# First attention of a two-layer block: score products in 32-row groups of the TensorE array

### What does this kernel compute?

```python
kv = c @ W_kv + b_kv                       # c: 4 x 77 x 256
k, v = split(kv per head)                  # 16 heads, 16 dimensions each
qh = layernorm(x) as (B, 16, 1024, 16)      # no projection of q
logits = einsum('bhqd,bhkd->bhqk', qh, k) / sqrt(16)
attn = softmax(logits, axis=-1)
values = einsum('bhqk,bhkd->bhqd', attn, v)
x = x + tanh(g_xattn[0]) * (values @ W_o + b_o)
```

### What was edited?

`G0` holds, in place of eight heads of 77 keys for each chunk of 128 rows, two heads for each group of 32 rows (154 columns). A score product now takes 32 rows of the transposed x and of `G0` and gives one pair of heads; 8 pairs times 3 parts are 24 products of 154 columns. Pairs whose rows lie in the first three row groups are issued in turn into three banks (`three_groups`); the pairs of the fourth group follow (`fourth_group`). The banks hold 4, 6 and 6 heads, in an order of their own. The x transposes of this attention now stand between the two, and the transposes of probabilities behind both. In the setup, four GpSimd operations make `G0`, where there were 14 on GpSimd and 2 on VectorE. The second attention keeps its work and its order.

```diff
-        G0 = view(region_b, 0, [2, B, C, (H // C) * SK], F16)
+        G0 = view(region_b, 0, [2, B, C, 2 * SK], F16)
...
-            def k_spread_lo(engine, b):
+            def k_spread(pool, part, done):
 
                 for c in range(C):
-                    engine.tensor_tensor(
-                        G0[:, 1, b, c, :].rearrange("p (h k) -> p h k", k=SK),
-                        kT0[:, 1, c, b * SK:(b + 1) * SK].unsqueeze(1).to_broadcast([P, H // C, SK]),
-                        mask16.unsqueeze(2).to_broadcast([P, H // C, SK]), ALU.mult).then_inc(s_g0l, 1)
+                    nc.gpsimd.tensor_tensor(
+                        G0[:, part, :, c, :].rearrange("p b (h k) -> p b h k", k=SK),
+                        kT0[:, part, c, :].rearrange("p (b k) -> p b k", k=SK).unsqueeze(2).to_broadcast([P, B, 2, SK]),
+                        mask16.unsqueeze(1).unsqueeze(3).to_broadcast([P, B, 2, SK]), ALU.mult).then_inc(done, 1)
...
                     if b in (B - 3, B - 2):
                         early(b + 3 - B)
-                    if b == B - 2:
-                        dve.wait_ge(s_kl, 1)
-                        k_spread_lo(nc.vector, B - 1)
...
-                    def scores(t, par, b, batch):
-                        wait(pe, exp_done, H * (t - 1) + HEADS_UP_TO[b + 1])
-                        for bank, o0, o1, c, g0 in pieces:
...
                     def step(s, par, b1, b2):
                         odd = 1 - par
                         if ok(s + 1):
                             pe.wait_ge(xlo_done, s + 2)
-                            scores(s + 1, odd, 0, b1)
-                            scores(s + 1, odd, 1, b1)
+                            before_x(s + 1, odd, b1)
+                        if layer == 0:
+                            transpose_x(s, par)
+                        if ok(s + 1):
+                            before_p(s + 1, odd, b1)
                         if ok(s - 1):
                             t = s - 1
                             pe.wait_ge(nrm_done, t + 1)
...
                         if ok(s + 1):
-                            scores(s + 1, odd, 2, b1)
...
+                            before_pv(s + 1, odd, b1)
+                        if layer != 0:
+                            transpose_x(s, par)
...
+        HEADS_OF_BANK0 = (4, 6, 6)
+        PAIRS_OF_BANK0 = ((2, 6), (0, 4, 3), (1, 5, 7))
+        HEAD_AT0 = [2 * n + k for pairs_of in PAIRS_OF_BANK0 for n in pairs_of for k in range(2)]
+
+        def scores0(pe, pS, sc_done, exp_done):
+
+            products = ((0, 0), (1, 0), (0, 1))
+
+            def product(par, batch, b, place, part):
+                n = PAIRS_OF_BANK0[b][place]
+                rows, c = slice(32 * (n % 4), 32 * (n % 4) + 32), n // 4
+                px, pg = products[part]
+                return nc.tensor.matmul(pS[:, b, place * 2 * SK:(place + 1) * 2 * SK], xT[rows, par, px, c, :],
+                                        G0[rows, pg, batch, c, :], start=(part == 0), stop=(part == 2))
+
+            def three_groups(t, par, batch):
+                wait(pe, exp_done, H * t)
+                for place in range(2):
+                    for part in range(3):
+                        for b in (1, 2, 0):
+                            last = product(par, batch, b, place, part)
+                last.then_inc(sc_done, 1)
+
+            def fourth_group(t, par, batch):
+                pe.wait_ge(sc_done, 3 * t + 1)
+                for b in (1, 2):
+                    for part in range(3):
+                        last = product(par, batch, b, 2, part)
+                    last.then_inc(sc_done, 1)
+            return three_groups, fourth_group, lambda t, par, batch: None
```

More of the change, by code:

```diff
@@ L156, in flamingo_kernel @@
         mask = view(region_a, 8000, [H // C])
-        mask16 = view(region_a, 8010, [H // C], F16)
+        mask4 = view(region_a, 8020, [4])
+        mask16 = view(region_a, 8030, [2], F16)
         S = view(work, 0, [2, HKP])
@@ L251, in sync @@
                 sp.wait_ge(s_vl, len(VGROUPS) * B)
-                sp.wait_ge(s_g0, C * B)
-                sp.wait_ge(s_g0l, C * B)
+                sp.wait_ge(s_g0, C)
+                sp.wait_ge(s_g0l, C)
             def gpsimd(pool, early):
@@ L274, in gpsimd @@
                 pool.wait_ge(s_c, 12)
-                nc.gpsimd.tensor_copy(mask16, mask).then_inc(s_c, 1)
+                nc.gpsimd.tensor_tensor(mask4, mask[:, 0:4], mask[:, 4:8], ALU.add).then_inc(s_c, 1)
                 pool.wait_ge(s_c, 13)
+                nc.gpsimd.tensor_tensor(mask16, mask4[:, 0:2], mask4[:, 2:4], ALU.add).then_inc(s_c, 1)
+                pool.wait_ge(s_c, 14)
                 pool.wait_ge(s_kh, 1)
[L279 to L284, removed]
+                k_spread(pool, 0, s_g0)
                 nc.gpsimd.tensor_tensor(kT0[:, 1], k_full, kT0[:, 0], ALU.subtract).then_inc(s_kl, 1)
@@ L287, in gpsimd @@
                 pool.wait_ge(s_kl, 1)
-                for b in range(B - 1):
-                    k_spread_lo(nc.gpsimd, b)
+                k_spread(pool, 1, s_g0l)
                 early(1)
@@ L327, in tensor @@
                     vw_product(pe, b, VB0[:, b % 2], W0, C, wo0)
-                pe.wait_ge(s_g0, C * B)
-                pe.wait_ge(s_g0l, C * B)
+                pe.wait_ge(s_g0, C)
+                pe.wait_ge(s_g0l, C)
             def vector(dve, early):
@@ L377, in vector, with attention @@
                         early(b + 3 - B)
-                    if b == B - 2:
-                        dve.wait_ge(s_kl, 1)
-                        k_spread_lo(nc.vector, B - 1)
             return sync, gpsimd, scalar, tensor, vector
-        def attention(name, before, pieces, Gof, layer, softmax_scale, ln_eps, affine, combine,
+        def attention(name, before, heads_of_bank, head_at, score_banks, layer, softmax_scale, ln_eps, affine, combine,
                       after=None):
@@ L433, in tile @@
                 return x_res[:, bass.ds(t, 1), :].rearrange("p a d -> p (a d)")
+            heads_up_to = [sum(heads_of_bank[:b]) for b in range(4)]
             FIRST, LAST = -5 if combine else -4, T + 2
@@ L472, in maximum @@
                     def maximum(t, par, b):
-                        h0, n = HEADS_UP_TO[b], HEADS_OF_BANK[b]
+                        h0, n = heads_up_to[b], heads_of_bank[b]
                         dve.wait_ge(sc_done, 3 * t + (b + 1))
@@ L480, in scaled_maximum @@
                     def scaled_maximum(t, par, b):
-                        heads = slice(HEADS_UP_TO[b], HEADS_UP_TO[b + 1])
+                        heads = slice(heads_up_to[b], heads_up_to[b + 1])
                         dve.wait_ge(max_done, 3 * t + (b + 1))
@@ L565, in step @@
                             wait(act, tp_done, s - 1)
-                            for h in range(H):
-                                b = sum(h >= end for end in HEADS_UP_TO[1:])
-                                at = (h - HEADS_UP_TO[b]) * SK
+                            for n in range(H):
+                                b = sum(n >= end for end in heads_up_to[1:])
+                                at, h = (n - heads_up_to[b]) * SK, head_at[n]
                                 if at == 0:
@@ L572, in step @@
                                 nc.scalar.activation(S[:, par, h * SK:(h + 1) * SK], pS[:, b, at:at + SK], ACT.Exp,
-                                                     bias=nmax[:, par, h:h + 1], scale=softmax_scale).then_inc(exp_done, 1)
+                                                     bias=nmax[:, par, n:n + 1], scale=softmax_scale).then_inc(exp_done, 1)
                             if layer == 0:
@@ L646, in _, with transpose_x @@
                 def _(pe):
-                    def scores(t, par, b, batch):
-                        wait(pe, exp_done, H * (t - 1) + HEADS_UP_TO[b + 1])
-                        for bank, o0, o1, c, g0 in pieces:
[L650 to L660, removed]
+                    before_x, before_p, before_pv = score_banks(pe, pS, sc_done, exp_done)
+                    def transpose_x(s, par):
+                        if ok(s + 2):
+                            t = s + 2
+                            pe.wait_ge(xin_done if affine else xn_done, per * (t + 1))
+                            wait(pe, xlo_done, t)
+                            for c in range(C):
+                                last = nc.tensor.transpose(pX[:, c, :], xnb[:, par, c * P:(c + 1) * P], ident[:])
+                            last.then_inc(tx_done, 1)
                     def step(s, par, b1, b2):
@@ new lines, in scores1, with bank, two_banks @@
+        def scores1(pe, pS, sc_done, exp_done):
+            def bank(t, par, batch, b):
+                wait(pe, exp_done, H * (t - 1) + HEADS_UP_TO[b + 1])
+                g0, width = HEADS_UP_TO[b] * SK, HEADS_OF_BANK[b] * SK
+                n = 0
+                for c in range(C):
+                    for px, pg in ((0, 0), (1, 0), (0, 1)):
```

(13 more changed lines are left out.)

### What did one profiled run look like?

The page is one execution under the profiler, slowest core; times in us unless marked ns, Lnnn a source line. Parts: engine busy times, 40 slices in busy tenths (PEclk is TensorE's granted clock), DMA queues, the critical chain, the costliest instruction groups (busy, mean ns, idle before and its releaser), DMA issues. The chain is left out here.

```text
span 1286.8 us, 29530 instructions
## 1 busy us (share of the span) xinstructions
PE 1136.8 (88%) x8932; PEld 910.2 (71%) x8933; DVE 937.3 (73%) x1836; ACT 668.2 (52%) x1799; POOL 577.0 (45%) x664
## 2 busy tenths in 40 slices
PE   6699999975049999999999999896899999977897
PEld 4478888843039989888988888694677777754443
DVE  4799999887965555555555555265899999976997
ACT  2499999837513323233323333253566666645775
POOL 4677777557611111111111111125899999730100
PEclk9799999978559999999999999998899999989999
DMA  5250000065012211111111112303111111000001
GB/s 169 83 172 10 1 1 1 1 204 189 0 50 87 57 45 49 49 49 49 49 49 45 48 45 48 103 20 67 34 34 34 33 34 34 17 1 1 34 33 66
DMA packets 51178, 67.33 MB, mean 52 GB/s; under 512 B 6708, under 2 KB 41648, under 8 KB 50993
## 3 DMA queue, kind: packets, MB, share of 16 engines
q1 hardware_dynamic: 44209, 47.69, 11.5%
q0 software_dynamic: 6912, 18.88, 5.4%
HBM read 47.95 MB, written 18.61 MB: 52 GB/s over the span
## 5 line engine op out<-in xcount | busy, mean ns | idle before, releaser
L1299 ACT ACTIVATE work<-banks,b_cols 128x256 f32<-128x256 f32 x312 | 131.0, 471 | 300.1 <-PE banks L1237 300.1
L572 ACT ACTIVATE work<-banks,nmax 128x77 f32<-128x77 f32 x1024 | 228.9, 388 | 0.2
L1237 PE MATMUL banks<-work,region_a 128*128 128x256 f16 x1872 | 225.7, 274 | 0.9 <-DVE work L1310 0.9
L691 PE MATMUL banks<-region_b,work 128*128 128x256 f16 x1920 | 222.3, 274 | 3.3 <-DVE x_res L511 3.3
L1252 PE MATMUL banks<-region_b,work 128*128 x1872 | 223.3, 273 | 0.0
L691 PEld LDWEIGHTS banks<-region_b,work 128*128 128x128 f16 x1920 | 188.8, 98 | 26.2 <-DVE work L499 2.9
L1237 PEld LDWEIGHTS banks<-work,region_a 128*128 x1872 | 183.9, 98 | 23.9 <-issue 1.2
L1252 PEld LDWEIGHTS banks<-region_b,work 128*128 128x128 f16 x1872 | 181.5, 98 | 20.3
L1317 DVE CAST work<-work 128x512 f16<-128x512 f32 x156 | 66.2, 424 | 151.7 <-ACT work L1299 151.5
L625 POOL TENSOR_TENSOR work<-work,srec 128x1232 f32<-128x1232 f32 x64 | 143.9, 2248 | 42.5 <-DVE srec L545 42.5
L1203 POOL COPY idx_ring<-slot_token 128x2 int32 (+1 forms) x41 | 7.5, 183 | 334.0 <-PE banks L1226 307.4
(11 more groups left out here) (223 smaller groups left out, 1729.9 us busy)
## 6 DMA issues: line engine op xcount, KB each, us to landing
ys<-work SPq DMA_DIRECT2D x39, 256.0 KB, 2.1
region_a<-in_L_ffn_W SPq DMA_DIRECT2D x31, 256.0 KB, 2.9
region_b<-in_L_ffn_W SPq DMA_DIRECT2D x7, 1024.0 KB, 8.1
x_res<-in_x SPq DMA_DIRECT2D x4, 1024.0 KB, 11.0
xs<-region_b SPq DMA_DIRECT2D x8, 512.0 KB, 3.7
out<-x_res SPq DMA_DIRECT2D x8, 512.0 KB, 2.9
wkv_early<-in_L_xattn_w_kv SPq DMA_DIRECT2D x6, 256.0 KB, 3.4
work<-xs,idx_ring POOLq DMA_INDIRECT x80, 2.8
```

The source lines that it names most:

```text
L572: nc.scalar.activation(S[:, par, h * SK:(h + 1) * SK], pS[:, b, at:at + SK], ACT.Exp, bias=nmax[:, par, h:h + 1], scale=softmax_scale).the ...
L691: last = nc.tensor.matmul(pO, PT[:, par, pp, j, :], VW[:, pv, b2, j, :], start=(n == 0), stop=(n == 3 * J - 1))
L1237: last = nc.tensor.matmul(banks[:, b, (f % 2) * TT:(f % 2) * TT + TT], wA[:, bass.ds(e, 1), o:o + P].rearrange("p a m -> p (a m)"), xgT[:, ...
L1299: nc.scalar.activation(hf[:, b % 2, k * TT:(k + 1) * TT], banks[:, b, k * TT:(k + 1) * TT], ACT.Gelu, bias=b1f[:, bass.ds(e * FC + (2 * b ...
```

### What were the times without the change?

| | |
|---|---|
| Median of 3 runs | 1287.52 us (1286.69 to 1287.94) |
| Profiled execution | 1288.54 us, span 1286.8 us |
| Mean granted TensorE clock | 0.944 |
| TensorE busy | 1136.8 us (88%), 8932 matmuls |
| VectorE busy | 937.3 us (73%) |
| ScalarE busy | 668.2 us (52%) |
| GpSimd busy | 577.0 us (45%) |
| ScalarE exponentials L572, both attentions | 1024, 388 ns each |

### Faster or slower?

Run time went up by 4.5%.

The changed kernel takes 1346.68 us (median of 4 runs, 1342.83 to 1348.41) against 1287.73 us for the kernel before on the same chip (1286.69 to 1288.37): a ratio of 1.045, 95% interval 1.0427 to 1.0474. The profiled execution took 1348.41 us, span 1346.7 us.

What follows compares the result with a forecast made beforehand. TensorE was taken to bound the first attention; a new loop of 7.5 us against 6.1 adds 43 us over 31 intervals, less 2.5 us of setup, giving 1328, plus 6 us allowance: 1334 us, range 1319 to 1360.

Steps and rivals of the forecast that it cites:

- TensorE was the bottleneck before, but barely: Steady part of the first attention: TensorE busy 50.00 of 50 us, VectorE 49.45, ScalarE 48.80; a tile takes 6.08 to 6.15.
- The new order closes a loop: First attention: next scores wait for all 16 exponentials, then transposes, large copy and cast precede the next exponentials; 43 us more.
- The size of the loop: One turn per tile in the first attention, exponentials to next exponentials: 7.5 us, against 6.1 before.
- The saving on the scores: TensorE's score products of a tile in the first attention: 0.9 us in place of about 1.75 us.
- The triples overlap: Score products in three row groups run at once: six triples take 0.45 us, like the fourth group's six products.
- The allowance for overlap and clock: 6 us added to the total for weight loads hindering full overlap and a clock sagging with new idle time.
- The setup's gain: Setup: VectorE loses two spreading operations of 3.54 us ahead of the last value products, saving perhaps 2.5 us.

### Why was the prediction right, and where its sizes were off?

**TensorE was the bottleneck before, but barely: right.** In a stretch of 50 us of the first attention it was busy for 50.00 us, VectorE for 49.45 and ScalarE for 48.80. Removing TensorE work could have given at most about 1% of that stage before the next engine was full.

**The new order closes a loop: right, and it is the main cause.** The prediction said that the scores now wait for all 16 exponentials, that the probability transposes stand behind them in TensorE's order, that ScalarE's large copy waits for those, and the next exponentials for the copy. A tile went from 6.15 us to 7.8 us at full clock; over 29 of the 31 intervals between tiles that is 48 us of the 59 us lost. With the old 128-row products and only this order and wait the kernel took 1350.2 us, so the narrow products are not to blame. With the narrow products kept, but two of three banks released after 12 exponentials and the last bank put behind the transposes, it took 1310.7 us and 6.94 us a tile. Wait and order were always changed together, so no run says what either would cost alone.

**The size of the loop: 7.5 us predicted, 7.75 to 7.84 us measured.** Every TensorE term was a little short: 0.51 us for the 18 interleaved products (0.45 predicted), 0.37 for the two x transposes up to the fourth group (0.25), 0.50 for the fourth group (0.45), 1.31 for the ten transposes (1.25); the release of the scores by the exponentials was 0.06 to 0.15 (0.1). That is 0.24 to 0.33 us a turn. The largest single error is in the x transposes: TensorE's weight loads pause for 0.17 us between them and the fourth group, and the prediction had no term for that. With the 128-row products in the same order the two x transposes took 0.22 us up to the next products. The fourth group waits for the 18 products before it, but in the turn at 163 us these had ended at 163.78 and the pause began at 163.91. The same 0.17 us stands ahead of the last bank's narrow products in the kernel of 1310.7 us, where the exponentials waited for had ended 1.9 us earlier, and at a granted clock of 0.50 the pause is 0.33 us. In all these places 32-row products follow 128-row ones, and no run here shows more of the cause.

**The saving on the scores: 0.85 us a tile predicted, 0.55 measured.** The prediction took 1.34 us, the length of nine old products, as their cost. From start to start they took 1.17 us, and a tile's twelve in the new order 1.56 us; the 24 narrow ones took 1.01.

**The triples overlap: right.** 18 narrow products issued in turn over three row groups take 0.51 us, 28 ns each; the six that share one row group take 0.50 us, 83 ns each. The Trainium skill ("TensorE: Matmul & The Clock Gate", Part 3, on packing small matmuls) says that products whose operands lie in different row groups run at the same time, and the trace agrees with its 28 against 83 ns.

**The allowance for overlap and clock: 6 us predicted, too small.** The overlap needed nothing of it, and the clock took nearly twice as much. The granted clock was 0.92 on average from 100 to 290 us, where it had been 1.00; tiles with slow transposes took 8.2 to 9.9 us. Summed over the twelve of them, what exceeds 7.8 us is 11.8 us. About 1 us of it was there before, whose first interval took 7.18 us in place of 6.15. With 12 unused products in TensorE's idle time the clock from 100 to 290 us stayed at 1.00 and the kernel took 1335.5 us, 11.2 us less, though its first interval still took 9.92 us. That the term exists was foreseen, only not its size.

**The setup's gain: 2.5 us predicted, 2.1 us measured, and used up by the first turns.** The first scores did start 2.1 us earlier, at 47.14 us, but the first large copy came 0.47 us later than before. With the old setup and the old products in the new order that copy came at 67.71 us, 2.5 us later than before (65.19) and 2.05 later than in the changed kernel (65.66). This step of the sum fell short: the gain came, but the sum had no term for the first turns of the new order, which run at a granted clock of 0.50 and cost more than it. How much of the 2.05 us is the setup and how much the narrow products in those turns, no run parts.

**In sum:** 1334 us predicted, 1346.7 measured, 12.7 us more: about 7 us from the loop's terms, about 5 from the clock, about 3 from the start (2.5 us credited, 0.5 us behind) and about 1 behind the last copy, less about 3 because the last two intervals of the attention do not run through the whole loop (5.50 and 5.07 us, where 31 full ones were assumed). Each figure is rounded.

**Why the wait was there.** Products that rotate over three banks need all three empty. The Trainium skill ("PSUM — Partial Sum Buffer", section on PSUM bank collisions) says that TensorE must not write a bank while another engine reads it, in the same 32 partitions, even at other columns. Releasing the rotation head by head, with ScalarE still reading the last bank, was therefore not tried, and no run here shows what such a collision does. The kernel before could give each bank back on its own, since each bank was filled on its own.

**Left open.** What brings the clock down is not fully settled. With the old wide products in the new order TensorE idled for the same 1.86 us before the scores, did 6.3 us of work in a turn of 8.16 us, and kept a clock of 1.00. With the narrow products and 4 unused products added it did the same 6.3 us in 7.8 us, idled less (1.42 us), and the clock was 0.92. The narrow score products therefore seem to have a part in it, though the turn was shorter too. With 12 unused products a tile the clock stayed at 1.00, with 4 it did not. Which property of the narrow ones counts, no run here shows.

### What carries over to other kernels?

When several engines are nearly full, look at what an operation must wait for and what stands behind it in program order before counting what it saves: write down the chain from the engine's release back to itself and add it from start-to-start times. Interleaving over all PSUM banks couples them, so that the first product waits for the last reader; if transposes or copies of another tile stand behind it on the same engine, they join the loop. Where such a loop can't be avoided, put only the work into it that the next turn needs, and let the rest follow.

### What did the runs show that was not expected?

- **A row group has a pace of its own.** 18 products over three groups took 0.51 us (28 ns each), 12 over two groups 0.50 us (42 ns each), 6 in one group 0.50 us (83 ns each): in every case about 83 ns for one product of a group. The wide products before took 1.17 us for nine products of 2,772 columns together, from start to start, 65 ns for 154 columns. Narrow products of one group are thus dearer than their columns, and the overlap is complete between groups. In the same order the narrow scores take 1.01 us a tile and the wide ones 1.56.
- **More TensorE work made the kernel faster**, by 11 us, where nobody waited for it.
- **The same idle time with a different clock.** 1.86 us of idle time a tile went with a granted clock of 1.00 with wide score products and of 0.92 with narrow ones, from 100 to 290 us; with narrow ones and as much work a tile as with wide ones it was still 0.92.
- **A pause between wide and narrow products.** Where the fourth group's 32-row products followed the 128-row transposes of x, the weight loads stood still for 0.17 us at full clock and for 0.33 us at a granted clock of 0.50.
